# First batch: rows in four transfers, gate weights turned on TensorE, small loads on SP, first two slices split on GpSimd

## The edit

The first batch's rows arrive in four transfers, each with a semaphore, and each tile's statistics and its normalised rows are signalled by tile. TensorE turns them tile by tile into four places of the larger PSUM tensor, without waiting for the splits. The gate weights are loaded as eight rows and turned by TensorE; ScalarE copies them into place. The other small loads are issued by SyncE behind the first four slices. ScalarE has a first activation ahead of its waits. It rounds slices 0 and 1 ahead of the turned rows, GpSimd makes their low parts, and only then sets `zs` to zero. VectorE makes the low parts of the other six.

```diff
--- before.py
+++ after.py
@@ -176,6 +176,7 @@
             w_dtg = sb("w_dtg", [P, KH, P], F32R)
             assert NHEADS + E <= DL
             dtg_raw = sb("dtg_raw", [P, KH, P])
+            gate_row = nc.alloc_sbuf_tensor_at("gate_row", [E, H], F32, offset=xnT_at.at - 4 * KH * L)
             after_r = sb("after_r", [P, P], F32R)
             cw = sb("cw", [P, CT, TAPS])
             cb = sb("cb", [P, CT])
@@ -198,6 +199,7 @@
                 sb(n, [P, C, NHEADS]) for n in ("dt", "dA", "dA_lo", "dt_in", "u", "w1", "ln_w", "dt_tmp")]
             dA_hi = sb("dA_hi", [P, C, NHEADS], F32R)
             nothing = sb("nothing", [P, 8])
+            first_use = sb("first_use", [P, 1])
             logits_b = sb("logits_b", [P, C, E])
             best_b = sb("best_b", [P, C, 8])
             best_at_b = sb("best_at_b", [P, C, 8], U32)
@@ -250,6 +252,11 @@
             w_loaded = [sem(f"w{i}_loaded") for i in range(STAGED)]
             zeros_made = sem("zeros_made")
             rows_zeroed = sem("rows_zeroed")
+            BY_POOL = 2
+            gate_loaded = sem("gate_loaded")
+            gate_turned = sem("gate_turned")
+            w_lo_pool = sem("w_lo_pool")
+            x0_loaded = [sem(f"x0{c}_loaded") for c in range(C)]
             w_hi = sem("w_hi")
             w_lo = sem("w_lo")
             x_loaded = sem("x_loaded")
@@ -294,7 +301,14 @@
 
             def w_needed(end):
 
-                return 3 + max(W_ORDER.index((end - 1) // WC), W_ORDER.index((end - 2 * P) // WC))
+                return max(W_ORDER.index((end - 1) // WC), W_ORDER.index((end - 2 * P) // WC))
+
+            def wait_split(e, n):
+
+                if n < BY_POOL:
+                    e.wait_ge(w_lo_pool, n + 1)
+                else:
+                    e.wait_ge(w_lo, n - BY_POOL + 3)
 
             def ps(name):
                 k, slot, _ = where[name]
@@ -349,7 +363,6 @@
                 g.memset(ident[:, :], 0.0).then_inc(const_made, 1)
                 g.memset(ones[:, :], 1.0).then_inc(const_made, 1)
                 g.memset(dtg_raw[:, :, :], 0.0).then_inc(const_made, 1)
-                g.memset(zs[:, :, :], 0.0).then_inc(zeros_made, 1)
                 pool.wait_ge(const_made, 3)
                 g.affine_select(out=ident[:, :], in_=ident[:, :], compare_op=ALU.not_equal, fill=1.0,
                                 base=0, pattern=[[-1, P]], channel_multiplier=1).then_inc(const_made, 1)
@@ -358,6 +371,12 @@
                 g.affine_select(out=after[:, :], in_=ones[:, :], compare_op=ALU.is_gt, fill=0.0,
                                 base=0, pattern=[[-1, P]], channel_multiplier=1).then_inc(const_made, 1)
                 pool.wait_ge(const_made, 6)
+                for n in range(BY_POOL):
+                    pool.wait_ge(w_hi, n + 2)
+                    cols = w_slice(n)
+                    g.tensor_tensor(w_part[1][:, :, cols], w_raw[n], w_part[0][:, :, cols].bitcast(F32),
+                                    ALU.subtract).then_inc(w_lo_pool, 1)
+                g.memset(zs[:, :, :], 0.0).then_inc(zeros_made, 1)
                 pool.wait_ge(param_loaded, 16 * NPARAM)
 
                 with pool.Fori(0, B) as b:
@@ -408,11 +427,20 @@
             @block.sync
             def _(sp):
                 with nc.allow_non_contiguous_dma(reason="small parameter tables"):
-                    sp.dma_start(xrow[:, :, :], x_tok[0]).then_inc(x_loaded, 16)
+                    for c in range(C):
+                        sp.dma_start(xrow[:, c, :], x_tok[0][:, c, :]).then_inc(x0_loaded[c], 16)
                     for n in range(STAGED):
                         sp.dma_start(w_raw[n], w_cols[:, :, w_slice(n)]).then_inc(w_loaded[n], 16)
+                    sp.dma_start(bias_row[:, :], dt_bias.partition_broadcast(P)).then_inc(param_loaded, 16)
+                    sp.dma_start(cw[:, :, :], conv_w.rearrange("(t p) k -> p t k", p=P)).then_inc(param_loaded, 16)
+                    sp.dma_start(cb[:, :], conv_b.rearrange("(t p) -> p t", p=P)).then_inc(param_loaded, 16)
+                    sp.dma_start(a_row[:, :], A.partition_broadcast(P)).then_inc(param_loaded, 16)
+                    for i in range(P // HD):
+                        sp.dma_start(d_col[i * HD:(i + 1) * HD, :],
+                                     D.rearrange("(j i) -> i j", i=P // HD)[i].partition_broadcast(HD)
+                                     ).then_inc(param_loaded, 16)
                 for n in range(STAGED, NW):
-                    sp.wait_ge(w_lo, n - STAGED + 3)
+                    wait_split(sp, n - STAGED)
                     sp.dma_start(w_raw[n % STAGED], w_cols[:, :, w_slice(n)]).then_inc(w_loaded[n % STAGED], 16)
 
 
@@ -423,7 +451,7 @@
                                  ).then_inc(rows_zeroed, 16)
 
                 def batch(b, last=False):
-                    sp.wait_ge(ln_done, b + 1)
+                    sp.wait_ge(ln_done, b + C)
                     sp.dma_start(xn_tok[b], xrow[:, :, :]).then_inc(xn_stored, 16)
                     sp.wait_ge(xn_stored, b * 16 + 16)
                     sp.wait_ge(xnT_lo, b * KH + KH)
@@ -464,12 +492,21 @@
                         ins = t.transpose(dst[:, c * P:(c + 1) * P], xrow[:, c, k * P:(k + 1) * P], ident[:, :])
                     return ins
 
+                def xn0(k):
+
+                    return psD[:, k // 2, k % 2 * L:(k % 2 + 1) * L]
+
                 pe.wait_ge(const_made, 6)
-                pe.wait_ge(ln_done, 1)
+                pe.wait_ge(gate_loaded, 16)
                 for k in range(KH):
-                    if k >= 2:
-                        pe.wait_ge(xnT_lo, k - 1)
-                    turn_x(psS[:, k % 2, :], k).then_inc(xn0_full, 1)
+                    ins = t.transpose(psD[:, 2, k * E:(k + 1) * E], gate_row[:, k * P:(k + 1) * P], ident[0:E, 0:E])
+                ins.then_inc(gate_turned, 1)
+                for c in range(C):
+                    pe.wait_ge(ln_done, c + 1)
+                    for k in range(KH):
+                        ins = t.transpose(xn0(k)[:, c * P:(c + 1) * P], xrow[:, c, k * P:(k + 1) * P], ident[:, :])
+                        if c == C - 1:
+                            ins.then_inc(xn0_full, 1)
                 pe.wait_ge(w_lo, 2)
 
                 with pe.Fori(0, B) as b:
@@ -503,7 +540,7 @@
                     def turn_next(c):
 
                         if c == 0:
-                            pe.wait_ge(ln_done, b + 2)
+                            pe.wait_ge(ln_done, b + C + 1)
                         wait_room(pe, b, f"xn{c}")
                         turn_x(ps(f"xn{c}"), c).then_inc(is_full(f"xn{c}"), 1)
 
@@ -522,7 +559,9 @@
                         first = ZT + 2 * j if j < XP else 2 * (j - XP)
                         wait_room(pe, b, f"p{j}")
 
-                        pe.wait_ge(w_lo, w_needed((first + 2) * P))
+                        if j == 0:
+                            wait_split(pe, BY_POOL - 1)
+                        wait_split(pe, w_needed((first + 2) * P))
                         for i in range(2):
                             ins = project(ps(f"p{j}")[:, i * L:(i + 1) * L], w_part, first + i)
                         ins.then_inc(is_full(f"p{j}"), 1)
@@ -592,25 +631,27 @@
                 with nc.allow_non_contiguous_dma(reason="small parameter tables"):
                     act.wait_ge(const_made, 3)
                     act.dma_start(dtg_raw[:, :, 0:NHEADS], w_cols[:, :, INNER + CONV:]).then_inc(dtg_loaded, 16)
-                    for k in range(KH):
-                        act.dma_start(dtg_raw[:, k, NHEADS:NHEADS + E],
-                                      gate_w[:, k * P:(k + 1) * P].rearrange("e p -> p e")).then_inc(dtg_loaded, 16)
-                    act.dma_start(bias_row[:, :], dt_bias.partition_broadcast(P)).then_inc(param_loaded, 16)
-                    act.dma_start(cw[:, :, :], conv_w.rearrange("(t p) k -> p t k", p=P)).then_inc(param_loaded, 16)
-                    act.dma_start(cb[:, :], conv_b.rearrange("(t p) -> p t", p=P)).then_inc(param_loaded, 16)
-                    act.dma_start(a_row[:, :], A.partition_broadcast(P)).then_inc(param_loaded, 16)
-                    for i in range(P // HD):
-                        act.dma_start(d_col[i * HD:(i + 1) * HD, :],
-                                      D.rearrange("(j i) -> i j", i=P // HD)[i].partition_broadcast(HD)
-                                      ).then_inc(param_loaded, 16)
-                act.wait_ge(dtg_loaded, 16 * (1 + KH))
+                    act.dma_start(gate_row[:, :], gate_w[:, :]).then_inc(gate_loaded, 16)
+
+                def round_slice(n):
+                    act.wait_ge(w_loaded[n % STAGED], 16 * (n // STAGED + 1))
+                    s.activation(w_part[0][:, :, w_slice(n)], w_raw[n % STAGED], ACT.Copy).then_inc(w_hi, 1)
+
+                s.activation(first_use[:, :], ones[:, 0:1], ACT.Copy)
+                act.wait_ge(gate_turned, 1)
```

(41 more changed lines are left out.)

## What the kernel has to compute

```python
# x: (8, 512, 512); W_in: (512, 2320); gate_w: (8, 512)
xn = _layernorm(x, axis=-1)
zxbcdt = xn @ W_in                       # z 1024, xbc 1280, dt 16
xbc = silu(causal_conv1d(xbc, conv_w, conv_b))
dt = softplus(dt + dt_bias)
y = ssd_chunked(x, dt, A, B, C, D)       # chunked state space product
s = (gated_rmsnorm(y, z, norm_w)) @ W_out
logits = xn @ gate_w.T                   # top 2 of 8 experts, and shared experts
g = silu(ffn(xn, logits))
x = x + s * g
```

## The kernel as it stood

| | before |
| --- | --- |
| median of 3 runs | 1844.69 us |
| profiled execution, its own time | 1841.6 us |
| its span | 1839.6 us |
| TensorE matmul busy | 1765.8 us, 96% of the span |
| VectorE, ScalarE, GpSimd busy | 1025.8, 788.1, 582.8 us |
| granted TensorE clock, mean | 0.992 |
| busy in 0 to 10, 10 to 20, 20 to 30, 30 to 40 us: TensorE | 0.00, 1.94, 6.58, 6.80 us |
| the same: ScalarE | 0.02, 1.81, 6.49, 6.49 us |
| the same: VectorE | 3.73, 3.56, 7.95, 6.39 us |
| TensorE in 40 to 50 and 50 to 60 us | 10.00, 10.00 us |

### Profiler output for the unedited kernel

One profiled execution on the slowest core, in us unless ns is written; L12 is line 12 of the kernel. 1 busy time (PEld: TensorE's weight loads), 2 busy tenths in 40 slices (PEclk: granted clock), 3 DMA queues, 4 the chain that ended last, 5 costly groups with the idle time before them and its releaser, 6 DMA issues. The chain is left out here.

```text
span 1839.6 us, 28689 instructions
## 1 busy us (share of the span) xinstructions
PE 1765.8 (96%) x9328; PEld 1457.9 (79%) x9329; DVE 1025.8 (56%) x1824; ACT 788.1 (43%) x1572; POOL 582.8 (32%) x687
## 2 busy tenths in 40 slices
PE   4999999999999999899999999899999999998999
PEld 3878777777777777677777777699999999987887
DVE  5777777777777777864333343324332333326776
ACT  3656565646474647512222232224433333322332
POOL 1242433333333434600000020233433443328451
PEclk9999999999999999999999999999999999999999
DMA  7330303030303032422422221533323332228996
GB/s 226 131 118 19 136 1 137 0 137 0 137 7 130 11 125 105 162 104 114 156 115 108 100 83 46 190 126 127 120 77 126 123 122 77 80 85 278 344 341 213
DMA packets 95685, 222.51 MB, mean 121 GB/s; under 512 B 18592, under 2 KB 30880, under 8 KB 91424
## 3 DMA queue, kind: packets, MB, share of 16 engines
q1 hardware_dynamic: 76064, 186.02, 27.5%
q0 software_dynamic: 10960, 35.92, 6.2%
q10 hardware_dynamic: 8624, 0.10, 0.3%
HBM read 138.90 MB, written 83.10 MB: 121 GB/s over the span
## 5 line engine op out<-in xcount | busy, mean ns | idle before, releaser
L456 PE MATMUL psD<-xnT_hi,w_in_hi 128*128 128x512 f32 x576 | 225.9, 392 | 0.0
L456 PE MATMUL psD<-xnT_hi,w_in_lo 128*128 128x512 f32 x576 | 224.6, 390 | 0.0
L456 PE MATMUL psD<-xnT_lo,w_in_hi 128*128 128x512 f32 x576 | 224.3, 389 | 0.0
L372 POOL TENSOR_TENSOR seg_rhs_hi<-upto,dA_hi 128x1024 fp32r<-128x1024 f32 x64 | 135.8, 2143 | 240.0 <-DVE dA_lo L811 240.0
L767 DVE SCALAR_TENSOR_TENSOR acc<-psD,cw,acc 128x511 f32<-128x511 f32 (+2 forms) x240 | 168.5, 744 | 26.7 <-ACT acc L624 23.1
L1290 DVE TENSOR_TENSOR s_hid<-s_psG,s_gate 128x512 f32<-128x512 f32 (+1 forms) x48 | 33.2, 691 | 218.8 <-ACT s_gate L1230 218.5
L632 ACT ACTIVATE seg_rhs_lo<-upto,dA_lo 128x128 fp32r<-128x128 f32 x512 | 153.8, 395 | 0.0
L1610 PE MATMUL psG<-we_hi,xsT_hi 128*128 128x352 f32 x552 | 146.5, 347 | 5.4 <-issue 4.4
L1756 DVE TENSOR_TENSOR hid<-psG,gate 128x352 f32<-128x352 f32 x69 | 36.1, 524 | 203.2 <-ACT gate L1689 203.1
L1610 PE MATMUL psG<-we_lo,xsT_hi 128*128 128x352 f32 x552 | 134.6, 325 | 0.0
L1610 PE MATMUL psG<-we_hi,xsT_lo 128*128 128x352 f32 x552 | 134.4, 325 | 0.0
(11 more groups left out here) (246 smaller groups left out, 4258.3 us busy)
## 6 DMA issues: line engine op xcount, KB each, us to landing
expert_rows<-eo SPq DMA_DIRECT2D x69, 256.0 KB, 2.0
mixer_y<-ybuf SPq DMA_DIRECT2D x32, 512.0 KB, 2.6
s_y_in<-mixer_y SPq DMA_DIRECT2D x32, 512.0 KB, 3.2
y_raw<-mixer_y SPq DMA_DIRECT2D x32, 512.0 KB, 6.4
xrow<-_attn_hidden_states_dram SPq DMA_DIRECT2D x9, 1024.0 KB, 6.6
xn_rows<-xrow SPq DMA_DIRECT2D x8, 1024.0 KB, 4.7
xn_turned<-xnT_hi SPq DMA_DIRECT2D x8, 1024.0 KB, 8.4
xn_turned<-xnT_lo SPq DMA_DIRECT2D x8, 1024.0 KB, 10.3
```

The source lines that it names most:

```text
L372: g.tensor_tensor(seg_rhs[0][:, half], upto[:, :].unsqueeze(1).to_broadcast([P, HH, P]), by_head(dA_hi[:, c, hs].bitcast(F32), P), ALU.mul ...
L456: ins = t.matmul(dst, w[s][:, k, j * P:(j + 1) * P], xnT[m][:, k, :], start=(n == 0), stop=(n == 3 * KH - 1))
```

## Measured

New time over old: 0.9985, so close to no change.

| | before | after |
| --- | --- | --- |
| median of 22 runs each, on the same chip | 1844.09 us | 1841.59 us |
| lowest to highest | 1842.78 to 1845.18 | 1837.53 to 1844.02 |
| ratio of the times, 95% interval | | 0.9985, 0.9978 to 0.9991 |
| profiled execution, its own time; its span | 1841.6; 1839.6 us | 1841.69; 1839.6 us |
| TensorE matmul busy | 1765.8 us | 1770.9 us |

The change makes the kernel 2.5 us faster, not 10. The lead is there at `dtt` (2.2 us) and goes through all eight batches.

The account below looks back on a forecast made before the run. The prediction took the kernel as TensorE bound after its first 39 us; pair 1 moving from 38.80 to 28.7 us, about 10 us, would move the end equally. It forecast 1834.5 us, range 1831 to 1838.5.

Parts of the forecast that it names:

- TensorE bounds the rest, so a gain ahead of pair 1 moves the end.: Behind the first 39 us: TensorE is busy 96% of the span, so nothing takes back the gain of about 10 us.
- Gate weights and slices 0 and 1 are ready early.: Start of the kernel, on ScalarE: gate copies done at 12.5 us, slices 0 and 1 at 14.9.
- GpSimd's subtractions take 2.2 us each and the turned rows are split at 18.3.: Ahead of pair 0: two subtractions end at about 18.4 us, so pair 0 starts at 19.2, some 9.3 us earlier.
- Slices 4 to 7 can be reloaded from 16.1, their four loads take 10.2 us, and the parameters have slack.: Weight reloads: start at 16.1 us instead of 26.44, so the last copy starts at about 26.3 instead of 36.64.
- Pair 1 at 28.7.: TensorE's second pair of the first projections: reached at 28.5 to 29 us instead of 38.80, about 10 us earlier.
- The way to a slower kernel: Parameters' small packets hold slices 4 to 7, GpSimd's subtractions crawl beside VectorE's: 12 us together, 1847 us; slower had 0.02.

## Afterwards

### Why the prediction was wrong

The main cause of the small gain: the change sets two new holds in front of the last weight slice, and each alone is enough to keep it late. GpSimd's work keeps VectorE from normalising the rows, and many small packets stand ahead of the reloads in their queue. With GpSimd's work taken out of that stretch alone the kernel took 1841.42 us, with few packets alone 1841.94, with both 1835.01, where the change as made took 1841.59 and the prediction was 1834.5. In that order the small projection was turned at 34.91, 35.70 and 30.79 us, and at 36.23 with the change as made. That the kernel without either hold comes out near the predicted number is in part luck: it reloads later than was forecast, and some 2.8 us of it lie in a later stage and are not shown to be the edits'.

- *TensorE bounds the rest, so a gain ahead of pair 1 moves the end.* Right. The changed kernel turns the small projection 2.2 us earlier (36.23 for 38.41); the first and the last copies of the logits are 2.2 and 1.9 us earlier, and the medians differ by 2.5.
- *Gate weights and slices 0 and 1 are ready early.* Right, and sooner than said: the gate copies were done at 8.8 us, for 12.5, and slice 1 was rounded at 11.9, for 14.9. This made the harm: GpSimd began at 10.36, when VectorE still had its last step and all products ahead of it.
- *GpSimd's subtractions take 2.2 us each and the turned rows are split at 18.3.* This step failed. A subtraction took 2.61 us, a small miss: the row it came from, 2143 ns for 1,024 columns, gives 2.4 for 1,152. What was left out, put at nothing, is what VectorE cannot do meanwhile: one tiny step of the normalisation went from 0.16 to 2.58 us, one product from 0.54 to 6.24, each until an instruction of GpSimd ended. With GpSimd's work out of that stretch the four products took 1.91 us instead of 7.60. Rows were ready at 20.6 instead of about 12.5, and the turned rows split at 25.5. The memset of 3.51 us, which stood in idle time before, was part of it.
- *Slices 4 to 7 can be reloaded from 16.1, their four loads take 10.2 us, and the parameters have slack.* This failed too. Issued from 15.5 on, the first two took up to 14.4 us to land, behind 1,280 packets each of taps and biases and twice 512 of D, and the 10.2 us became 19.0. Before, these stood in ScalarE's own queue, and the reloads landed in 3.7 to 6.4 us; with all small loads given back to that queue they landed in 4.5 to 6.2, though some of the small packets were still moving. The parameters had slack; what stood behind them had none. With both holds gone the four loads took 10.1 us, so the forecast's number was right for a kernel without them.
- *Pair 1 at 28.7.* The changed kernel reached it at 36.6, and with both holds gone at 31.4, so some 5.3 of the missing 7.9 us are these two. It can't be divided between them: they overlap. The rest is mostly that this kernel, in which VectorE makes all low parts, reloads from 18.9 us and not from 16.1.
- *The way to a slower kernel* named both places, packets and the two engines side by side, at 12 us together. Some 7.9 us of that came true at pair 1; the direction was wrong for the engines (VectorE's steps grew by 2.4 and 5.7 us, GpSimd's subtractions took 2.61 where 2.4 was due by size). It was used only as a way to a slower kernel, at 0.02. That a part of it might eat the gain, which is what happened, had at most the 0.07 for a time within 0.2% of before, far too little for two holds that the diff itself sets up.
- Not in the prediction at all: TensorE's granted clock. If the small projection is turned at 36.23, the first logits copy follows 47.8 us later, as before. In the six kernels of the experiments TensorE's clock had fallen there (0.50 to 0.72 over 5 us at or just behind the turn), and it followed 49.2 to 50.5 us later. This is why the kernel without GpSimd's work, with the turn at 34.91, gained nothing in time. The changed kernel itself lost nothing by it (1.00 from 20 to 80 us).

The Trainium skill's page "SBUF — State Buffer", section "🔬 SBUF: two separate sides", states that VectorE and GpSimd share one pair of ports and that it goes to one of them for a whole instruction while "the other fully blocks". By the Trainium skill's page this holds for an instruction of VectorE that runs in one of its 2-port modes, and, against one of GpSimd that reads SBUF, for one with two inputs in SBUF. The traces agree. Held were the 128x4 step (two inputs in SBUF), 2.58 us beside a subtraction of 2.61, and a low part of a weight slice (two inputs in SBUF), 2.53 us for 1.36 beside a subtraction. Not held were the same low parts beside the memset, which reads nothing (1.35 or 1.36 us in four kernels), and those of the turned rows, with one input in PSUM, beside a subtraction (0.68 us each). The product, a `tensor_scalar`, was held by the memset too; no run shows which mode it ran in.

The Trainium skill's page "DMA: Bandwidth & Descriptors", section "🔬 Queues, rings and completion order", says that on each engine descriptors are consumed in ring order, and that SyncE and ScalarE have a row of rings each. That fits what the runs showed: reloads land in 3.8 to 6.3 us with few packets ahead of them in their own row, and in 4.5 to 6.2 with the many in the other row. Order on each engine does not by itself account for the 10 us in which no engine moved a byte of the reloads while the small packets filled 5.1% of the 16 engines' time; what paced those packets is open.

Open: which of the two subtractions and the memset costs how much of the end; what sets TensorE's clock in the stage of the shared experts, whose length follows it from profile to profile (360.5 us at 0.98 in 780 to 860 us, 363.2 at 0.94); and why the clock fell in a kernel where TensorE had waited 2.4 us for the copy and not in the changed kernel, which waited 2.9.

### What to carry to other kernels

Before a step goes to GpSimd, look at what VectorE does in those very microseconds, and at where both instructions have their operands. Where they hold each other, on a critical chain the cost is the rest of GpSimd's instruction, however small VectorE's is; where one of VectorE's inputs lies in PSUM, or GpSimd only writes and VectorE subtracts, these traces show no cost. Before a load changes its queue, count its packets and see what stands behind it: a few loads of 2 to 20 KB in tiny pieces kept a load of 576 KB from landing for up to 14.4 us. And where two holds end near the same time, taking away one shows nothing: try both together before a cause is ruled out.

### What the runs showed of the hardware that was not expected

- A waiting VectorE instruction need not get its turn between two GpSimd instructions. In the changed kernel a product that started at 13.03 waited through the rest of the second subtraction and the whole memset behind it, 6.24 us, though the step before it had ended with the first subtraction.
- GpSimd's hold on VectorE goes by the pair of instructions. A memset of 3.5 us held a product for its whole length in the changed kernel and did not touch a subtraction of two inputs in SBUF (1.36 us beside it, with both holds taken out).
- The issue itself of a small load can hold its engine. With the small loads on ScalarE the issue of the load of A took 5.88 us, behind the many packets of taps and biases; with few packets ahead of it, on SyncE, the same load took 0.43. On SyncE the biases' issue took 3.90 with 1,280 packets and 0.43 with 128; a reload's took 0.37 at the least.
- TensorE's granted clock was 0.50 in the 5 us behind a wait of 9.1 us, and 0.66 in the 5 us around the end of waits of 2.4 and 3.0 us, the lower level for a part of them; this cost 2.7, 1.4 and 1.6 us. Behind waits of 2.9 and 3.2 us (changed kernel and before) it stayed at 1.00.
